# Softmax reciprocals by Newton steps on GpSimd, the row store one step later, and the last two value batches in three pieces

## The diff under test

VectorE no longer takes the reciprocal. GpSimd computes it with an integer first guess and three Newton steps, ten operations in a chain, each waiting for the one before. SyncE issues the row store of the unit before ahead of the o_in loads of a step, where it issued that of the same unit behind them. The last two value batches of a unit, 1024 columns together, run in three pieces (344, 344 and 336 columns) behind chunks 0 to 2 of the next step, where they ran in four of 256 behind chunks 0 to 3, and ScalarE copies pv one exponential earlier.

```diff
+LAST_COLS = (0, 344, 688, 2 * QB)
+INV_MAGIC = float(0x7ef31200)
+INV_STEPS = 3
...
                     if sums:
+                        if not (isinstance(s, int) and s == 1):
+                            store_rows(s - 1)
                         load_sums(s)
-                        store_rows(s)
...
+            def pv_last(s, t, n):
+
+                lo, hi = LAST_COLS[n:n + 2]
+                for b in range(NBATCH - LATE, NBATCH):
+                    at = QB * (b - (NBATCH - LATE))
+                    if max(lo, at) < min(hi, at + QB):
+                        if lo <= at:
+                            pv_ready(s, b)
+                        pv_cols(t, b, max(lo - at, 0), min(hi - at, QB))
...
                         if b >= 0 and exp:
-                            pv_batch(s, t, b, half)
-                        if b < 0 and prev:
-                            pv_batch(s - 1, 1 - t, NBATCH + b, half)
+                            if half == 0:
+                                pv_ready(s, b)
+                            pv_cols(t, b, half * (QB // 2), (half + 1) * (QB // 2))
+                        if prev and j // 2 < len(LAST_COLS) - 1:
+                            pv_last(s - 1, 1 - t, j // 2)
...
-                    if j == BATCH + PV_AT + 2 and prev:
+                    if j == BATCH + PV_AT + 1 and prev:
                         copy_pv(s)
...
-            def invert(s):
-
-                wait(dve, o_summed, s)
-                nc.vector.reciprocal(inv_sum[:, :], o_sum[:, 1, :]).then_inc(inv_ready, 1)
...
+            def invert(s):
+
+                done = (1 + 3 * INV_STEPS) * (s - 1) + 1
+                total = o_sum[:, 1, :]
+                nc.gpsimd.tensor_scalar(inv_sum[:, :].bitcast(I32), total.bitcast(I32), -1.0, INV_MAGIC, ALU.mult, ALU.add).then_inc(inv_ready, 1)
+                for n in range(INV_STEPS):
+                    wait_alone(pool, inv_ready, done + 3 * n, pool_turns)
+                    nc.gpsimd.tensor_tensor(inv_rest[:, :], total, inv_sum[:, :], ALU.mult).then_inc(inv_ready, 1)
+                    wait_alone(pool, inv_ready, done + 3 * n + 1, pool_turns)
+                    nc.gpsimd.tensor_scalar(inv_rest[:, :], inv_rest[:, :], -1.0, 2.0, ALU.mult, ALU.add).then_inc(inv_ready, 1)
+                    wait_alone(pool, inv_ready, done + 3 * n + 2, pool_turns)
+                    nc.gpsimd.tensor_tensor(inv_sum[:, :], inv_rest[:, :], inv_sum[:, :], ALU.mult).then_inc(inv_ready, 1)
+                wait_alone(pool, inv_ready, done + 3 * INV_STEPS, pool_turns)
...
                 wait_alone(pool, o_stored, DMA * (s - 1), pool_turns)
-                wait_alone(pool, inv_ready, s, pool_turns)
+                invert(s)
                 nc.gpsimd.tensor_tensor(o_out[:, :], o_sum[:, 0, :], inv_sum[:, :], ALU.mult).then_inc(o_scaled, 1)
```

More of the change, by code:

```diff
@@ L154, in build @@
         inv_sum = sb("inv_sum", [P, QW])
+        inv_rest = sb("inv_rest", [P, QW])
         o_out = sb("o_out", [P, QW])
@@ L394, in _ @@
             step(63, 0, ahead=False)
+            store_rows(UNITS - 2)
             load_sums(UNITS - 1)
@@ L515, in max_scores, with pv_ready, pv_cols @@
                     ins.then_inc(ring_full, 1)
[L517 to L525, removed]
+            def pv_ready(s, b):
+                pe_wait(st_taken, item_base(s) + BATCH * (b + 1))
+                if b == 0:
+                    wait(pe, ranks_copied, 1)
+                    pe_wait(pv_copied, s)
+                    pe_wait(v_unit_ready, s + 1)
+            def pv_cols(t, b, lo, hi):
                 for j in range(BATCH * b, BATCH * (b + 1)):
@@ L528, in pv_batch @@
                     last = nc.tensor.matmul(pv[c:c + VCOL, lo:hi], v_unit[:, t, j, :], probs[:, j % PBUFS, lo:hi],
-                                            start=(j < 4 and half == 0), stop=(j >= KT - 4), skip_group_check=True)
-                if half:
+                                            start=(j < 4 and lo == 0), stop=(j >= KT - 4), skip_group_check=True)
+                if hi == QB:
                     last.then_inc(pv_done, 1)
+            def pv_last(s, t, n):
[6 more added lines that the diff above has]
+                        pv_cols(t, b, max(lo - at, 0), min(hi - at, QB))
             def step(i, t, maxima=True, exp=True, prev=True):
@@ L567, in _ @@
             step(63, 1, maxima=False)
-            for b in range(NBATCH - LATE, NBATCH):
-                pv_batch(127, 1, b, 0)
-                pv_batch(127, 1, b, 1)
+            for n in range(len(LAST_COLS) - 1):
+                pv_last(127, 1, n)
             for n in range(TILES):
@@ L810, in negate, with step @@
                 nc.vector.tensor_reduce(neg_max[:, t, :], chunk_max[:, t, :, :], axis=X_AXIS, op=ALU.max, negate=True).then_inc(neg_ready, 1)
-            def step(i, t, sums=True, between={}):
+            def step(i, t, between={}):
                 u = 2 * i + t + 2
@@ L818, in step @@
                         between[c]()
-                    if c == CHUNKS - 2 and sums:
-                        invert(u - 2)
                     max_chunk(u, t, c)
@@ L863, in place_tokens @@
                 nc.vector.tensor_copy(slots[:, :], top[:, :]).then_inc(slots_ready, 1)
-            step(-1, 0, sums=False)
+            step(-1, 0)
             dve.wait_ge(ranks_ready, 1)
             nc.vector.tensor_copy(ranks[:, :, :, :].rearrange("p a t e -> p (a t e)"), pv[:, :]).then_inc(ranks_copied, 1)
-            step(-1, 1, sums=False)
+            step(-1, 1)
             dve.wait_ge(ranks_copied, 1)
-            step(0, 0, sums=False, between={6: sum_tiles})
+            step(0, 0, between={6: sum_tiles})
             step(0, 1, between={3: count_blocks, 10: place_tokens})
@@ L875, in _ @@
             negate(UNITS - 1, 1)
-            for s in range(UNITS - 2, UNITS + 1):
-                invert(s)
             dve.wait_ge(bias_added, TILES)
```

## The computation

```python
# x: (1, 4096, 256), 16 heads of 16, 8 experts with 1024 hidden units
xn = layernorm(x)
q, k, v = split(xn @ Wqkv + bqkv)                    # per head (4096, 16)
attn = softmax(q @ k.T / sqrt(16), axis=-1)          # 4096 x 4096 per head
att = concat_heads(attn @ v) @ Wout + bout
e = argmax(xn @ wr + br, axis=-1)                    # one expert for each token
ffn = gelu(xn @ w1[e] + b1[e]) @ w2[e] + b2[e]
return x + att + ffn
```

## Baseline

| what | value |
|---|---|
| time, median of 3 | 3013.28 us |
| profiled execution, its own time and span | 3007.37 us, 3005.6 us |
| TensorE busy (matmul) | 2857.8 us (95%) |
| VectorE busy | 2531.9 us (84%) |
| ScalarE busy | 2387.9 us (79%) |
| GpSimd busy | 584.3 us (19%) |
| 500 to 1300 us: VectorE, ScalarE, GpSimd busy | 787.68, 740.82, 181.78 of 800 us |
| 1400 to 2500 us: VectorE, ScalarE, GpSimd busy | 1079.40, 1014.54, 192.91 of 1100 us |
| GpSimd bias add of a tile (first half of the steps) | 0.73 us each |
| TensorE's granted clock in both stretches | 1.00 |

### Profiler output for the unedited kernel

The page is one execution under the profiler, slowest core; times in us unless marked ns, Lnnn a source line. Parts: engine busy times, 40 slices in busy tenths (PEclk is TensorE's granted clock), DMA queues, the critical chain, the costliest instruction groups (busy, mean ns, idle before and its releaser), DMA issues.

```text
span 3005.6 us, 98048 instructions
## 1 busy us (share of the span) xinstructions
PE 2857.8 (95%) x26610; PEld 1168.1 (39%) x26610; DVE 2531.9 (84%) x2663; ACT 2387.9 (79%) x4498; POOL 584.3 (19%) x1530
## 2 busy tenths in 40 slices
PE   6989999999999999999999999999999999889998
PEld 3423333333333333333333333333333333378887
DVE  5699999999999999999999999999999999221111
ACT  5269999999999999999899999999999999612221
POOL 0002222222222222222111111111111111112331
PEclk9889999999999999999999999999999999999999
DMA  6313333333333333333323333323333333355553
GB/s 196 82 38 62 63 63 63 63 63 63 61 60 63 63 60 61 63 63 63 64 62 62 63 63 62 63 63 63 63 63 59 61 63 63 83 213 197 206 218 119
DMA packets 310716, 246.63 MB, mean 82 GB/s; under 512 B 249105, under 2 KB 286231, under 8 KB 292503
## 3 DMA queue, kind: packets, MB, share of 16 engines
q1 hardware_dynamic: 303770, 229.91, 34.2%
q0 software_dynamic: 6912, 16.28, 1.5%
HBM read 186.77 MB, written 27.04 MB: 71 GB/s over the span
## 4 chain that ended last, share of the span: by engine, by line
PE 83%; issue 5%; DVE 4%; ACT 4%; POOL 1%; SPq 1%; DMA 1%; POOLq 0%; ACTq 0%; DVEq 0%
PE pv L528 35%; PE st L502 30%; PE ring L599 5%; PE st L610 5%; PE ring L511 4%; DVE chunk_max L798 3%; ACT big L677 2%; PE ring L472 2%; ACT pv_sb L670 1%; POOL v_unit L927 1%; PE st L445 1%; SPq L350 1%; PE st L588 0%; DVE stats L737 0%; DMA o_in<-pv_sb 0%
## 5 line engine op out<-in xcount | busy, mean ns | idle before, releaser
L677 ACT ACTIVATE big<-st 128x512 f32<-128x512 f32 x4096 | 2200.4, 595 | 261.2 <-PE st L502 171.0
L798 DVE TENSOR_REDUCE chunk_max<-ring 128x1 f32<-128x1024 f32 x2048 | 2342.3, 1209 | 39.7 <-PE ring L511 39.5
L528 PE MATMUL pv<-big,v_unit 128*32 128x256 f32 x16384 | 1310.3, 391 | 63.8 <-POOL v_unit L927 36.9
L511 PE MATMUL ring<-keys,queries 48*128 48x512 f16 x4096 | 1289.8, 394 | 17.4 <-DVE chunk_max L798 15.6
L502 PE MATMUL st<-queries,keys 51*128 51x512 f16 x4096 | 1263.1, 382 | 4.6
L502 PEld LDWEIGHTS st<-queries,keys 51*128 51x128 f16 x4096 | 332.7, 93 | 902.8 <-issue 830.7
L528 PEld LDWEIGHTS pv<-big,v_unit 128*32 128x32 f32 x16384 | 326.5, 108 | 719.8 <-issue 706.9
L511 PEld LDWEIGHTS ring<-keys,queries 48*128 48x128 f16 x4096 | 410.5, 110 | 70.9 <-DVE chunk_max L798 43.7
L954 POOL TENSOR_TENSOR o_pairs<-o_in 128x256 f32<-128x256 f32 x128 | 93.5, 731 | 1283.1 <-DMA o_in<-pv_sb 1283.1
L697 ACT ACTIVATE big<-ring,b_sb 128x256 f32<-128x256 f32 x184 | 77.2, 471 | 241.2 <-PE ring L599 241.2
L599 PE MATMUL ring<-big,v_all 128*128 128x256 f32 x736 | 164.3, 382 | 0.8 <-DVE big L887 0.8
(11 more groups left out here) (96 smaller groups left out, 744.6 us busy)
## 6 DMA issues: line engine op xcount, KB each, us to landing
keys<-k_parts SPq DMA_DIRECT2D x256, 256.0 KB
v_all<-w SPq DMA_DIRECT2D x46, 1024.0 KB, 6.8
keys<-k_parts SPq DMA_DIRECT2D x256, 128.0 KB
o_in<-pv_sb SPq DMA_DIRECT2D x1024, 32.0 KB, 2.2
queries<-q_parts SPq DMA_DIRECT2D x256, 32.0 KB
queries<-max_parts SPq DMA_DIRECT2D x384, 1.0 KB
x_sb<-x SPq DMA_DIRECT2D x4, 1024.0 KB, 9.5
token_rows<-wide SPq DMA_DIRECT2D x4, 1024.0 KB, 4.6
```

What stands on the lines that cost most here:

```text
L511: ins = nc.tensor.matmul(ring[:, c % 2, half, :], queries[0:SPLIT_ROWS, t, qt:QB:QT], keys[0:SPLIT_ROWS, t, kc * KCHUNK + half * 512:kc * ...
L528: last = nc.tensor.matmul(pv[c:c + VCOL, lo:hi], v_unit[:, t, j, :], probs[:, j % PBUFS, lo:hi], start=(j < 4 and half == 0), stop=(j >= K ...
L677: nc.scalar.activation(probs[:, j % PBUFS, :], st[:, j % STBUFS, :], ACT.Exp, scale=0.25).then_inc(st_taken, 1)
L798: nc.vector.tensor_reduce(chunk_max[:, t, c // NKC, c % NKC:c % NKC + 1], ring[:, c % 2, :, :].rearrange("p a b -> p (a b)"), axis=X_AXIS, ...
```

## Timing with the edit

Run time went up by 5.0%.

The changed kernel takes 3164.55 us (median of 4 runs, 3156.33 to 3165.37) against 3012.6 us before (median of 4): a ratio of 1.0497, 95% interval 1.048 to 1.0514. It is 152 us slower.

A forecast was written before the change was run, and what follows sets the result against it. The prediction took VectorE to pace steps before and the GpSimd and SyncE loop after: 19.0 us, 20.4 against 18.9 in 64 token-placing steps, 96 us lost, little won elsewhere, giving 3105 us, range 3035 to 3165.

The forecast's parts named there:

- The loop as the new limit: Closed loop of shift parts, o_in loads, sums, scaling and next shift parts: 19.0 us a step, 20.4 with token placing.
- 1.10 us of spare time ahead of the maxima: GpSimd's slack before the change, ahead of the next maxima in a step with the slot scatter.
- 4.7 us of new work: Ten dependent operations on GpSimd, estimated at 4.7 us, where o_sum to o_out waited 0.77 us.
- One link: GpSimd's shift parts and v_unit copy come late in the loop, and TensorE waits for them in order; no separate size given.
- The terms of the loop: Up to o_in landed 10.1 us, o_pairs and o_sum 1.4, inversion 4.9, o_out 0.3, shift parts 2.3: 19.0 us.
- the slot work: Slot copies and scatter on GpSimd, adding 2.1 us to one step of a pair in the token-placing half.
- the row store: SyncE's row store between the shift rows' issue and the o_in issues, about 0.9 us with its gaps.
- the half without token work: Steps that place no tokens: loop of 19.0 us, no better than before, nothing much won.
- the 96 us of the forecast's sum: Loss in the 64 token-placing steps: 20.4 us against 18.9, 64 times 1.5 us.
- VectorE as the limit before: VectorE paces a step of about 19 us: sixteen reduces at 1.14 us, plus the reciprocal at 0.55 us.
- 0.4 us a step for taking its reciprocal away: Gain from VectorE losing the reciprocal and TensorE reaching the next value batch earlier: roughly 0.4 us in some 126 steps.
- the faster case of about 2960 us: Ten operations run shorter or overlap o_in loads, VectorE still paces at 18.6 us a step; faster given 0.13.

## Afterwards

### Why the direction was right and the loss larger than forecast

**The main cause.** The ten-operation reciprocal on GpSimd lies in a closed loop through two lightly used engines: the shift parts of a unit (its negated row maxima, split by GpSimd for the score matmuls), SyncE's issues for them and for o_in (the value results, regrouped by DMA), the o_in transfer, the sums, the reciprocal, the scaling, and only then the next shift parts. The loop became 20.70 us a step in the 64 steps that also place tokens and 19.58 in the others, against 18.96 and 18.97 before, which makes 149 of the 152 us lost. With the same ten operations moved out of the loop, into the time in which GpSimd waits for o_in, the kernel took 3006.35 us instead of 3164.55; with the reciprocal back on VectorE it took 3004.89. The row store that SyncE now issues ahead of the o_in loads lengthens the same loop: with the ten operations left in it and only the store put behind the loads, the kernel took 3034.67 us. So most of the loss needs both, the ten operations and the store's new place: the ten operations with the store behind the loads cost about 22 us, the store's new place without them nothing.

**The loop as the new limit: right, and shown.** The forecast read GpSimd's 1.10 us of spare time ahead of the maxima as all there was for 4.7 us of new work. In the trace after, that wait is zero, and SyncE waits up to 6.9 us for the shift parts. Direction and mechanism were right and the size was short: the forecast was 3105 us, 3035 to 3165, and 3164.55 lies half a microsecond inside the end of that range, so that it held is luck. One link was another than forecast: TensorE was to wait for the shift parts and for v_unit (GpSimd's copy of the unit's values). It met the loop at o_in instead: in 500 to 1300 us it waited 44.4 us for ScalarE's copy of pv, which must wait until the o_in loads have read the last one, 5.3 us for the shift rows and never for v_unit.

**The terms of the loop: slightly small.** The chain of ten operations, estimated at 4.7 us, took 4.58, and the slot work, 2.1, took 2.2. Forecast were 19.0 us for a step without token work and 20.4 for one with; measured were 19.58 and 20.70. Three terms were short. From the shift parts to o_in landed 10.1 us were counted and 10.4 measured: the row store, at 0.9 us with its gaps, took 1.58 with 0.73 of gap ahead of it and 0.20 behind; put behind the o_in loads it gave back 1.34 us in each token-placing step. Between o_sum and the chain's first operation 0.36 us passed, where 0.18 was counted. And in the half without token work GpSimd paused 0.40 us ahead of the shift parts in about every second step, which was not counted. These few tenths in each of 126 steps are the difference between the 96 us of the forecast's sum and the 149 measured. Nearly 40 us of it come from the half without token work, which was put at next to nothing because the loop was set against the 18.9 us of before and came out level.

**VectorE as the limit before, and 0.4 us a step for taking its reciprocal away: wrong.** The forecast had VectorE pace the step, as sixteen reduces of 1.14 us and a reciprocal of 0.55 nearly fill it. But in 1500 to 2500 us of the kernel before VectorE waited for TensorE's score tiles in nearly every step, 15.3 us in 52 waits. The run with the chain out of the loop had no reciprocal on VectorE and took 18.93 us a step; the run with the reciprocal on VectorE took 18.93 us too. TensorE paced: with the ten operations out of the loop, its matmuls are all but 1.3% of the work that ended last in 1800 to 1840 us. Its chunk across the change of step takes about 1.5 us instead of 1.12, with the reciprocal or without; before, VectorE caught up there on what the reciprocal had cost it. The gain of about 0.4 us in each step, and with it the faster case of about 2960 us, therefore had no ground: the kernel could hardly win from this change even without the loop.

**The pieces.** The earlier end of the last value batches was counted with the reciprocal as part of that gain. With the reciprocal on VectorE and the store order and the pieces kept, the kernel was 0.3% faster than before, and with the pieces undone in the changed kernel it took 3157.4 us, about as much as with them. From chunk 15 to the first value batch of the next unit TensorE took 6.71 us before and 6.62 with the pieces and the chain out of the loop (1506.78 to 1513.49 and 1807.86 to 1814.48): the wait for v_unit fell from 0.63 to 0.28 us, and longer chunks gave most of it back. How the 0.3% divides between pieces and store order was not tried.

The Trainium skill, "Perfetto Trace Analysis", section "Identifying the Most-Contended Engine", takes the engine of highest occupancy as the one to optimize first, TensorE judged by its matmul rate and weight loads instead. Here the engines that set the pace after the change were busy for 30% (GpSimd) or only issued transfers, so this case's trace does not agree: the occupancies here said nothing about a loop whose members wait for each other.

The Trainium skill, "GPSIMD Engine Reference", section "4.1 Engine selection", sends elementwise work to VectorE and calls GpSimd about half as fast for two inputs. No run here times one operation on both engines, so the factor isn't shown: one reciprocal on VectorE took 0.55 us, its ten steps on GpSimd 4.58 us. Moved to where nobody waited, the ten steps cost nothing, so what decided was their place.

### What to carry to other kernels

Before work is moved to an engine with a low busy share, follow that engine's waits once around a step until they come back to it, and add up the loop: what it has to spare is the idle time ahead of an input that comes from outside the loop (before the change 1.10 us for the maxima in the step with the scatter and 2.58 in the one with the bias add), not its idle share. A long wait for data of the same loop (10 us for o_in here) is no spare time for work that stands behind it, and is free room for work that can be put ahead of it. And before an instruction is taken off a busy engine, look whether the engine that feeds it has a pause at that very place.

### What the runs showed of the hardware that was not expected

A stall of TensorE took more of TensorE's time than its own length in the changed kernel. The windows around one (length, busy time of PE, PEld, DVE, ACT, POOL, then the granted clock, DMA share, GB/s):

```profile
712.00:716.00 4.00, 2.75 (x20) 0.71 (x20) 3.92 (x4) 2.31 (x5) 0.33 (x1) 1.00 0.35 62
716.00:718.00 2.00, 1.50 (x12) 0.44 (x12) 0.21 (x1) 1.88 (x5) 1.28 (x4) 0.76 0.70 166
718.00:720.00 2.00, 2.00 (x14) 0.35 (x12) 1.23 (x1) 1.10 (x3) 1.25 (x5) 0.50 0.76 194
720.00:722.00 2.00, 2.00 (x14) 0.34 (x12) 1.23 (x1) 1.10 (x3) 1.22 (x5) 0.50 0.22 33
...
724.00:728.00 4.00, 4.00 (x48) 1.24 (x48) 3.90 (x4) 3.75 (x8) 1.33 (x5) 1.00 0.05 1
```

After a wait of 1.74 us for the pv copy the granted clock fell to 0.50, the lower of its two levels (1.2 of 2.4 GHz), from 718 to 722 us, and a chunk there took 1.99 us (718.04 to 720.03) instead of 1.12. Over 500 to 1300 us it was 0.96 on average, against 1.00 before. The loop set the time all the same: with the store behind the loads the clock was back at 1.00, and the token-placing step fell by the 1.34 us by which the loop was shorter.

The issue of eight o_in transfers takes 5.2 us of SyncE's queue, about 0.65 each, and one row store with its gaps 1.3 us of the loop. At this grain the issuing queue is part of the path as much as the transfer, whose landing took 1.7 us from the end of the last issue to GpSimd's start.
